# An attention loop with half of each batch's output projection made in the next batch, and a new order of work on TensorE, VectorE and ScalarE

**Profile.** One profiled execution on the slowest core, in us unless ns is written; L12 is line 12 of the kernel. 1 busy time (PEld: TensorE's weight loads), 2 busy tenths in 40 slices (PEclk: granted clock), 3 DMA queues, 4 the chain that ended last, 5 costly groups with the idle time before them and its releaser, 6 DMA issues. The chain is left out here.

```text
span 2192.8 us, 43828 instructions
## 1 busy us (share of the span) xinstructions
PE 1834.8 (84%) x10080; PEld 1372.5 (63%) x10081; DVE 1153.8 (53%) x3293; ACT 893.8 (41%) x2473; POOL 824.7 (38%) x704
## 2 busy tenths in 40 slices
PE   5704888888878888888788888789999999999969
PEld 5603665656756656566566565567777777777744
DVE  7696655747646557476475574223333333333325
ACT  3312654636636546366265463222333333333311
POOL 0042332313313323233143231355666666666630
PEclk9957999999999999999899999899999999999989
DMA  8882423323324233223242332987677677777769
GB/s 300 309 257 61 123 86 96 109 88 91 97 84 127 85 98 107 89 87 103 83 125 87 97 105 67 270 207 109 110 118 115 108 117 117 117 112 118 117 160 356
DMA packets 191354, 285.64 MB, mean 130 GB/s; under 512 B 30582, under 2 KB 133118, under 8 KB 188002
## 3 DMA queue, kind: packets, MB, share of 16 engines
q0 software_dynamic: 60528, 96.90, 23.6%
q1 hardware_dynamic: 75602, 121.45, 18.1%
q10 hardware_dynamic: 55104, 66.19, 10.1%
HBM read 128.07 MB, written 134.14 MB: 120 GB/s over the span
## 5 line engine op out<-in xcount | busy, mean ns | idle before, releaser
L1234 POOL DMA_INDIRECT sums<-e_y,e_row x288 | 447.3, 1553 | 327.9 <-DVE e_y L1222 151.7
L720 POOL DMA_INDIRECT slot_rows<-m_row,m_idx x256 | 265.0, 1035 | 738.9 <-ACT m_sc L772 664.0
L772 ACT ACTIVATE m_sc<-m_sc,m_low 128x512 f32<-128x512 f32 (+3 forms) x512 | 283.1, 553 | 301.9 <-DVE m_low L893 300.7
L893 DVE CUSTOM_DVE_ANT_0 m_sc<-m_psS,cst 128x512 f32<-128x512 f32 (+3 forms) x512 | 240.4, 488 | 164.3 <-PE m_psS L1035 131.7
L1263 PE MATMUL e_psH<-e_w,e_xt 128*128 x1152 | 324.8, 405 | 0.1
L1263 PE MATMUL e_psY<-e_w,e_ht 128*128 x1152 | 302.2, 385 | 0.0
L1222 DVE TENSOR_SCALAR e_y<-e_psY,e_row 128x256 f32<-128x256 f32 x288 | 139.3, 484 | 244.0 <-PE e_psY L1263 160.9
L1035 PE MATMUL m_psS<-m_ks,m_qs 96*128 96x256 f32 (+2 forms) x512 | 180.6, 394 | 86.3 <-DVE m_low L893 80.7
L1215 DVE TENSOR_SCALAR e_relu<-e_psH 128x256 f32<-128x256 f32 x288 | 122.3, 424 | 232.6 <-PE e_psH L1263 232.6
L1197 ACT ACTIVATE e_xt<-e_psX 128x256 f32<-128x256 f32 x288 | 110.6, 384 | 283.4 <-PE e_psX L1252 283.4
L1263 PEld LDWEIGHTS e_psH<-e_w,e_xt 128*128 128x128 f32 x1152 | 196.9, 190 | 39.5 <-issue 0.5
(11 more groups left out here) (178 smaller groups left out, 3062.2 us busy)
## 6 DMA issues: line engine op xcount, KB each, us to landing
e_row<-slot_rows ACTq DMA_DIRECT2D x288, 144.5 KB, 2.5
m_qs<-m_qhi SPq DMA_DIRECT2D x264, 64.0 KB, 2.0
e_w<-in_w SPq DMA_DIRECT2D x64, 256.0 KB, 4.1
m_qs<-m_qlo SPq DMA_DIRECT2D x132, 64.0 KB, 2.0
f_xt<-in_x SPq DMA_DIRECT2D x8, 1024.0 KB, 9.3
xnt_hi<-f_hi SPq DMA_DIRECT2D x8, 1024.0 KB, 4.3
xnt_lo<-f_lo SPq DMA_DIRECT2D x8, 1024.0 KB, 7.6
sums<-empty POOLq DMA_DIRECT2D x32, 256.0 KB, 2.9
```

Source lines behind the costliest of these rows:

```text
L720: pool.indirect_dma_start(out=xs, out_offset=bass.IndirectOffsetOnAxis(ap=idx[u][:, k:k + 1], axis=0), in_=row[u][:, :], in_offset=None).t ...
L772: nc.scalar.activation(cols, cols, ACT.Exp, bias=low[:, h % 2, i:i + 1], scale=-1.0, accum_out=total[:, h % 2, i:i + 1]).then_inc(exp_done, 1)
L893: nc.vector.tensor_tensor_reduce(out=sc[:, h % 2, SPC[i]:SPC[i] + n], in0=psS[k % 2][:, 0:n], in1=mask[:, S - n:S], scale=1.0, scalar=3.0e ...
L1234: pool.indirect_dma_start(out=sums[u % 2], out_offset=bass.IndirectOffsetOnAxis(ap=row[u % NR][:, ROW - 1:ROW].bitcast(U32), axis=0), in_= ...
```

**Timings so far.**

| what | value |
|---|---|
| device time, median of 3 | 2186.95 us |
| the profiled execution: its time, its span | 2194.32 us, 2192.8 us |
| granted TensorE clock, mean of the span | 0.946 of full |
| busy share of the span: TensorE, VectorE, ScalarE, GpSimd | 84%, 53%, 41%, 38% |
| copies of the values tile (`place_values`), one ahead of the loop and one at the end of each batch | 9, the first starts at 194.5 us, the last at 1360.2 us |

**Task.**

```python
xn = _layernorm(x)                                  # x: (8, 512, 512)
# attention: 16 heads of 32, one shared key/value head
q = xn @ w_q.T                                      # 512 -> 512
k, v = split(xn @ w_kv.T)                           # 512 -> 32 + 32
q, k = apply_rotary(q * w, pos, xscale), apply_rotary(k * w, pos, 1.0 / xscale)
attn = softmax(causal(einsum('bnih,bjh->bnij', q, k)))
out = einsum('bnij,bjd->bind', attn, v) @ w_proj.T + b_proj
# feed-forward: 32 routed experts (top 8 of 32 in 4 groups) in a latent space, and a shared expert
shared = square(relu(xn @ shared_up_w.T)) @ shared_down_w.T     # 512 -> 1024 -> 512
routed = (sum of 8 weighted experts of xn @ fc1_w.T) @ fc2_w.T
return x + out + shared + routed
```

**Modification.** Of the four output projections of a batch two stay at its end, and the last two are made in slots 0 and 1 of the next batch, behind the first two score tiles. VectorE adds them in the same slots. The result is stored in two halves, the second one in slot 2 of the next batch. The first batch is written out ahead of the loop, since it has no batch before it, and two projections and half a store follow behind the loop. In a slot, TensorE now makes `down` behind the first two score tiles, then the last two score tiles, then the first group of transposes, the value product, `up`, and the other transposes. The queries of the next batch's first heads (`q0`) move from slot 16 to behind the last slot. ScalarE makes all four exponentials of a head before it copies a transposed tile. VectorE makes the shared expert's squares between the second and the third score tile, adds the shared expert's result to `res` ahead of `scale` and no longer behind it, and adds the bias in four parts in slots 5 to 8. The wait of TensorE on its own `y_step` is gone; VectorE waits on `y_step` itself.

```diff
--- before.py
+++ after.py
@@ -673,7 +673,7 @@
             stack(0, 0, -1)
             with sp.Fori(0, B) as b:
                 stack(b, 1, b)
-                sp.wait_ge(saved, b * 16 + 16 * BASE)
+                sp.wait_ge(saved, b * 32 + 16 * BASE)
                 sp.dma_start(res[:, :, :], x[bass.ds(b * S, S), :].rearrange("(i p) d -> p i d", p=P)
                              ).then_inc(res_in, 16)
                 stack(b, 2, b)
@@ -762,7 +762,7 @@
                 copy_out(-1, name)
             for name in ("q0", "kv"):
                 high(-1, name)
-            with act.Fori(0, B) as b:
+            def batch(b, first):
                 def exps(h, i):
                     k = h * TB + ROWS.index(i)
                     act.wait_ge(s_out, at(b, NH * TB, k + 1))
@@ -787,7 +787,7 @@
                 def keep(c):
 
                     act.wait_ge(pv_done, at(b, KC, c + 1))
-                    act.wait_ge(y_done, at(b, 8, 0))
+                    act.wait_ge(y_done, at(b, 4, 0))
                     nc.scalar.activation(ot[:, c, :], psO[:, :], ACT.Copy).then_inc(o_out, 1)
 
                 def shared(s):
@@ -802,31 +802,40 @@
                 for s in range(NSLOT):
                     t = s - 1
                     if s < NH:
-                        for i in ROWS[:3]:
+                        for i in ROWS:
                             exps(s, i)
+                    if s == 2 and not first:
+                        store(b - 1, 1, at(b, 8, 0))
                     if 0 <= t < NH:
                         ta(t, 0)
-                        tb(t)
                     if s < NH:
-                        exps(s, ROWS[3])
                         shared(s)
                     if s > HC and s % HC == 1:
                         keep(s // HC - 1)
                     if s - 2 in Q_AT:
                         high(b, f"q{Q_AT[s - 2]}")
                     if 0 <= t < NH:
+                        tb(t)
                         ta(t, 2)
                     if s in Q_AT:
                         copy_out(b, f"q{Q_AT[s]}")
-                    if s == NH:
-                        copy_out(b, "q0")
+                copy_out(b, "q0")
+                copy_out(b, "kv")
                 high(b, "q0")
-                copy_out(b, "kv")
                 high(b, "kv")
-                act.wait_ge(y_out, at(b, 8, 8))
-                act.dma_start(partial[bass.ds(b * S, S), :].rearrange("(i p) d -> p i d", p=P),
-                              res[:, :, :]).then_inc(saved, 16)
-            act.wait_ge(saved, 16 * (BASE + B))
+                store(b, 0, at(b, 8, 6))
+
+            def store(b, half, added):
+
+                act.wait_ge(y_out, added)
+                act.dma_start(partial[bass.ds(b * S + half * SHALF, SHALF), :].rearrange("(i p) d -> p i d", p=P),
+                              res[:, 2 * half:2 * half + 2, :]).then_inc(saved, 16)
+
+            batch(0, True)
+            with act.Fori(1, B) as b:
+                batch(b, False)
+            store(B - 1, 1, at(B, 8, 0))
+            act.wait_ge(saved, 16 * (BASE + 2 * B))
 
         @block.vector
         def _(dve):
@@ -880,7 +889,7 @@
             for name in ("q0", "kv"):
                 low_part(-1, name)
             place_values(-1)
-            with dve.Fori(0, B) as b:
+            def batch(b, first):
                 def mask_and_min(h, i):
                     k = h * TB + ROWS.index(i)
                     dve.wait_ge(s_done, at(b, NH * TB, k + 1))
@@ -913,47 +922,61 @@
                     nc.vector.tensor_tensor(sqlo[:, s % 2, :], sq[:, :], sqhi[:, s % 2, :].bitcast(F32),
                                             ALU.subtract).then_inc(sqlo_made, 1)
 
-                def add_result(k, i):
-
-                    dve.wait_ge(y_done, at(b, 8, 2 * k + i + 1))
-                    if k < 2:
-                        dve.wait_ge(res_made, at(b, 1, 1))
-                    else:
-                        dve.wait_ge(y_out, at(b, 8, 2 * (k - 2) + i + 1))
-                    r_ = res[:, 2 * (k % 2) + i, :]
-                    nc.vector.tensor_tensor(r_, psY[i][:, :], r_, ALU.add).then_inc(y_out, 1)
-
                 for s in range(NSLOT):
                     if s < NH:
-                        for i in ROWS:
-                            mask_and_min(s, i)
+                        mask_and_min(s, ROWS[0])
+                        mask_and_min(s, ROWS[1])
+                    if 1 <= s <= NH:
+                        shared(s - 1)
                     if s - 1 in Q_AT:
                         rotate(b, f"q{Q_AT[s - 1]}", (0,))
+                    if s < NH:
+                        mask_and_min(s, ROWS[2])
+                        mask_and_min(s, ROWS[3])
+                    if s in (0, 1) and not first:
+                        add_result(b, 6 + s - 8)
+                    if s in (9, 17):
+                        add_result(b, 2 * (s // 8 - 1))
+                        add_result(b, 2 * (s // 8 - 1) + 1)
                     if s - 2 in Q_AT:
                         rotate(b, f"q{Q_AT[s - 2]}", (1,))
-                    if 1 <= s <= NH:
-                        shared(s - 1)
                     if s < NH:
                         scale(s)
                     if s - 2 in Q_AT:
                         low_part(b, f"q{Q_AT[s - 2]}")
-                    if s == 4:
-                        dve.wait_ge(res_in, b * 16 + 16)
-                        dve.wait_ge(bp_in, 16)
-                        nc.vector.tensor_tensor(res[:, :, :], res[:, :, :], bp[:, :].unsqueeze(1).broadcast_to([P, TB, D]),
-                                                ALU.add).then_inc(res_made, 1)
-                    if s in (9, 17):
-                        add_result(s // 8 - 1, 0)
-                        add_result(s // 8 - 1, 1)
+                    if 5 <= s < 5 + TB:
+                        add_bias(b, s - 5)
                 rotate(b, "q0")
                 low_part(b, "q0")
                 rotate(b, "kv")
                 low_part(b, "kv")
-                add_result(2, 0)
-                add_result(2, 1)
+                add_result(b, 4)
+                add_result(b, 5)
                 place_values(b)
-                add_result(3, 0)
-                add_result(3, 1)
+
+            def add_bias(b, i):
+                dve.wait_ge(res_in, b * 16 + 16)
+                if isinstance(b, int):
+                    dve.wait_ge(bp_in, 16)
+                nc.vector.tensor_tensor(res[:, i, :], res[:, i, :], bp[:, :], ALU.add).then_inc(res_made, 1)
+
+            def add_result(b, n):
+
+                k, i = n % 8 // 2, n % 2
+                if k < 2:
+                    dve.wait_ge(y_step, at(b, NH, 8 * k + 8))
+                    dve.wait_ge(res_made, at(b, TB, TB))
+                else:
+                    dve.wait_ge(y_done, at(b, 4, n // 8 * 4 + 2 * k + i - 3))
+                    dve.wait_ge(y_out, at(b, 8, n - 3))
+                r_ = res[:, 2 * (k % 2) + i, :]
+                nc.vector.tensor_tensor(r_, psY[i][:, :], r_, ALU.add).then_inc(y_out, 1)
+
+            batch(0, True)
+            with dve.Fori(1, B) as b:
+                batch(b, False)
+            add_result(B, -2)
+            add_result(B, -1)
 
         @block.tensor
         def _(pe):
@@ -975,7 +998,7 @@
             def project(b, name, whi, wlo):
 
                 bank_free(b, name)
-                if name == "q0" and not isinstance(b, int):
+                if name == "q0" and not (isinstance(b, int) and b < 0):
                     pe.wait_ge(xh_in, b * 32 + 32)
                     pe.wait_ge(xlo_in, b * 32 + 32)
                 for c in range(KC):
@@ -998,7 +1021,7 @@
             queries(-1, 0)
             project(-1, "kv", wkv_hi, wkv_lo)
             turn_values(-1)
-            with pe.Fori(0, B) as b:
+            def batch(b, first):
                 def up(s):
                     tok = slice(s // 8 * SHALF, (s // 8 + 1) * SHALF)
                     cols = slice(s % 8 * P, (s % 8 + 1) * P)
@@ -1018,9 +1041,6 @@
                         mm = three(pe, psY[i][:, :], (sqhi[:, s % 2, tok], sqlo[:, s % 2, tok]),
                                    (down_hi[:, s % 8, :], down_lo[:, s % 8, :]), s % 8 == 0, s % 8 == 7)
                     mm.then_inc(y_step, 1)
-                    if s % 8 == 7:
-                        pe.wait_ge(y_step, at(b, NH, s + 1))
-                        pe.sem_inc(y_done, 2)
 
                 def scores(h, i):
                     k = h * TB + ROWS.index(i)
@@ -1072,46 +1092,49 @@
                     if j == 2:
                         mm.then_inc(pv_done, 1)
 
-                def attention_result(k, i):
-
-                    pe.wait_ge(y_out, at(b, 8, 2 * (k + 1) + i + 1))
-                    tok = slice((2 * k + i) * P, (2 * k + i + 1) * P)
-                    for c in range(KC):
-                        mm = pe.matmul(psY[i][:, :], ot[:, c, tok], wproj[:, c, :], start=(c == 0), stop=(c == KC - 1))
```

(45 more changed lines are left out.)

**Outcome.** The edit saved 7.4% of the run time.

The changed kernel takes 2023.3 us (median of 9 runs, 2017.1 to 2034.4) and the kernel before 2187.1 us (10 runs): a ratio of 0.9257, interval 0.9233 to 0.9282, or 164 us less. The forecast was 2065 us with a lower bound of 2025 us: the right side, with a gain of 122 us where 164 us came.

A forecast was written before the change was run, and what follows sets the result against it. TensorE sets the middle stage's pace, with gaps: 13.5 us of waits plus clock make 16 us a batch, 130 us for eight, cut to 120 us. Predicted 2065 us, range 2025 to 2125 us.

The forecast's parts named there:

- the batch's end: Third score tile waits 3.81 us for VectorE's last two additions; projections moved to slots 0 and 1 gain 4.5 us a batch.
- `down` waiting for `res`: TensorE's wait for the addition to `res`, up to 3.4 us once a batch; adding ahead of `scale` gains 3.3 us.
- `q0` waiting for the next tokens: TensorE's 3.0 us a batch wait for the next tokens goes with `q0` behind the last slot: 2.7 us gained.
- short waits, by the slot order: Ordinary slots' waits for VectorE, some 6 us for score tiles and 2.6 us for `sqlo`; a third goes: 3 us a batch.
- clock: Lower granted clock behind three long waits: 3.4 us for one, 4 us counted for three, half possibly given back elsewhere.
- the 10 us held back: Gain cut from 130 to 120 us because VectorE and ScalarE come near TensorE's pace once the gaps close.
- The feared cost: Late `q0` leaves the next batch's first scores waiting; with stalled transposes, 3 us a batch net loss, 2210 us; slower 0.04.

**Why the forecast had the right side and too small a gain.**

**The cause.** (`down` is the shared expert's second-layer product of a slot, `res` the batch's result tile, `q0` the projection of the next batch's first queries, `scale` the division by the sums.) The gain of 164 us is TensorE's idle time in the attention loop, 180.8 to 51.5 us, and 34.6 us of its busy time, which runs at a granted clock of 0.99 and no longer 0.95. Three parts of the change make it. The new lists of ScalarE and VectorE within a slot are the largest: with the old order on all three engines the kernel took 2103.8 us, 80 us more, of which TensorE's own order is 6 us. Moving two output projections into the next batch comes next: with all four at the batch's end it took 2093.1 us, 70 us more. The late `q0` is third: back in slot 16 it cost 29.5 us. These come to 180 us and not 164. One reason stands in the traces: with all projections at the batch's end VectorE starts about 5 us late behind each of six jumps, and in the kernel before 2.8 us, so the 70 us hold a cost that the kernel before did not have (an estimate: 2.2 us x 6 = 13 us). The bias in four parts and the missing wait of TensorE on `y_step` stayed in every run and were not tried alone.

**The sum, term by term, in us a batch.** The measured column is read from the traces before and after: waits for the four terms of idle time, busy time for the clock.

| term | forecast | measured |
|---|---|---|
| the batch's end | 4.5 | 2.5 |
| `down` waiting for `res` | 3.3 | 3.3 |
| `q0` waiting for the next tokens | 2.7 | 3.0 |
| short waits, by the slot order | 3 | about 7 |
| clock | 2.5 of a counted 4 | 4.3 |
| all | 16 | 20.5 |

The terms come to 20.1 us; the rest is in smaller waits. The time fell 2 us below the stated range of 2025 to 2125 us. The step of the forecast that failed is the slot order's term, the furthest off: 4 us a batch, 32 us in eight. The clock's (14 us) and the 10 us held back are smaller.

**The slot order was sized too small by far.** The prediction had the new order take a third of the short waits, 3 us a batch. Between the kernels before and after, the waits for row minima outside the batch's end fell by 28 us, those for squares (`sqlo`) by 18.7 us and those for `relu` by 9.7 us, in all about 7 us a batch. Put back in the changed kernel, the old order costs 79 us in the middle stage, 10 us a batch. The wrong step was to take a share of the waits listed before, a third, for whose size no row stood; `relu` was not in the list. A head goes around between the engines once a slot (score, row minimum, exponential, division, then transposes), and two lists had to change together. With TensorE's order alone old the kernel took 2029.0 us, within noise of the changed one; with ScalarE's old as well 2105.2 us; with VectorE's old as well, and ScalarE's new, 2083.1 us; with all old 2103.8 us. With the copies ahead of the last exponential and the squares early, VectorE waited 167.3 us in all for exponentials. With the squares late they fill part of that time (73.0 us of such waits are left), but then `down` waits for them, 30.8 us. That both lists have to be new is shown by the four times; how they cover for each other is read from these waits and not shown by a run of its own.

**The batch's end: right that projections fill it, wrong about what it is, and sized too large.** The prediction said that TensorE waits 3.81 us for its third score tile because VectorE has to add the last two projections first. But the last addition ended 2.73 us before the first row minimum began, and nothing stood between them but VectorE's jump back to the head of its loop. With the projections at the batch's end and VectorE's loop written out, so that it never jumps, the kernel took 2039.6 us and not 2093.1 us, and TensorE waited 0.98 us with both additions still ahead of it. The additions are thus worth about 1 us of the wait. So 54 of the 70 us that the moved projections are worth in the changed kernel are the hiding of this late start; the trace of before had it in plain sight as an idle time put down to "issue". The Trainium skill (Runtime: NRT & Kernel Launch, Instruction fetch mechanics) says that a taken branch to a target outside the current window of instructions forces a fetch before execution goes on, and names this as one reason why kernels prefer full unrolling. The late start that went away with the jump agrees; no run here shows the fetch itself. The credit was 4.5 us a batch. In the traces 3.8 and 1.0 us of waiting at each of seven jumps became 0.56 and 1.76 us at each of six, 34.0 to 13.6 us or 2.5 us a batch. Less came than was forecast; the traces show beside it that VectorE's late start itself grew, from 2.7 us to 3.1 and 1.6 us, and why it grew is open. With all projections at the batch's end it was 4.95 us, and TensorE waited 6.11 us.

**The wait for `res`: size right, cause wrong.** The 3.3 us a batch went away, as forecast, but the place of the additions ahead of `scale` was not needed for it. With them back behind it the kernel took 2022.3 us and waited 0.6 us a batch, so the new slot order alone takes nearly all of it. With the old slot order and the early additions the same product still waited 1.71 us, now for the squares behind the additions, so the place alone is worth about half.

**The wait for the tokens: right.** Forecast were 2.7 us a batch and some clock; the wait was 24.0 us in the kernel before, 3.0 us a batch, and is 0 now, and came back at 25.4 us when `q0` stood in slot 16 again. The feared cost, `q0` too late for the next scores, did not come: the changed kernel waits for the stacked queries once, 1.4 us, and the late `q0` costs 0.7 us a batch in a wait for ScalarE's copy of it.

**The clock was cut for no reason that a row gave, and 10 us were held back.** One long wait was priced at 3.4 us from its rows, all three long waits together at 4 us, and "half of it given back" left about 2.5 us in the 16 us a batch (13.5 and 4 would be 17.5). The busy time fell by 4.3 us a batch. With all projections at the batch's end, behind a wait of 6.11 us, the granted clock was 0.50 and three products took 1.28 us, where they took 0.69 us at 1.00 in the changed kernel; so a long wait is paid for a second time. The sum itself was 130 us; the 10 us kept back because VectorE and ScalarE come near to TensorE's pace had no row either. VectorE is busy 696 us and ScalarE 621 us in the changed stage of 1002 us, and there was room.

**What to carry to other kernels.**

Look at the first instruction of every engine behind a loop's jump: an idle time put down to "issue" there is paid at each jump. It can be hidden by giving the bottleneck engine work that needs nothing of that engine, or taken away by writing that one engine's loop out; both were measured here. Where several engines pass a tile around once a slot, do not price a new order as a share of the waits listed, and change the lists together: with TensorE's list old in all four, both other lists old took 2103.8 us, one of them new 2105.2 or 2083.1 us, both new 2029.0 us. And count a long wait of TensorE twice, once as waiting and once as the slow products behind it. Short waits cost less of this: over the changed kernel the old order on all three engines added 83 us of idle time and no busy time, the old order on TensorE and VectorE 47 us and 8 us.

**What the runs showed of the hardware.**

VectorE's late start behind its jump is not one number: 2.73 us in the kernel before, 3.08 us and another 1.58 us before the second tile in the changed one, 4.95 us with the projections at the batch's end. Where it enters its loop for the first time, without a jump back, it is 0.25 and 0.36 us in the last two, and with the loop written out there is none. ScalarE's was 3.8 us where it became visible. Why VectorE's differs between versions of the program was not tried. The queue that brings instructions moved less when VectorE's loop was written out: 106 packets and 0.87 MB with the projections at the batch's end, 83 packets and 0.68 MB with the loop written out as well.
